# Projection pieces in two neighbouring gaps, output additions ahead of normalising, a shorter inverse square root

### What is the reference?

```python
def quat_norm(q, eps=1e-06):
    r, i, j, k = jnp.split(q, 4, axis=-1)
    n = jnp.sqrt(r * r + i * i + j * j + k * k + eps)
    return jnp.concatenate([r / n, i / n, j / n, k / n], axis=-1)
...
q = quat_norm(quat_linear(x, qW, qb))
k = quat_norm(quat_linear(x, kW, kb))
v = quat_linear(x, vW, vb)
scores = jnp.einsum('bthd,bshd->bhts', q_, k_) * scale      # 16 heads of 16
scores = scores + jnp.mean(jnp.sin(J[:T])) * 0.1
attn = jax.nn.softmax(scores, axis=-1)
out = jnp.einsum('bhts,bshd->bthd', attn, v_).reshape(B, T, D)
return quat_linear(out, oW, ob)
...
x = _layernorm(x + attention(x))
x = _layernorm(x + ffn(x))     # shared and 16 routed experts, top 4
```

### What does the change do?

The three projection pieces are each split into two halves of 12 matmuls (two of the four quaternion components each), in neighbouring gaps; the output halves, formerly two gaps apart, are neighbours too, with an empty gap behind each pair. On VectorE the output product is added right behind the inverse root, and normalising follows it. The inverse root, used here and in both layer norms, has two refinements in place of three, the second a quadratic one, with a shifted seed and scaling: ten operations in place of twelve.

```diff
--- before.py
+++ after.py
@@ -48,7 +48,8 @@
 XS = 256.0
 
 
-RSQRT = ("x", "half", "y0", "u1", "v1", "y1", "u2", "v2", "y2", "u3", "v3", "y3")
+RSQRT = ("x", "half", "y0", "u1", "v1", "y1", "u2", "v2", "p2", "y2")
+SEED, FIRST, SHRINK = float(0x5f1ffff9), 2.38924456, 0.703952253
 
 
 def rsqrt(dve, V, S, rnd, last, y, x, u, eps, scale):
@@ -57,18 +58,22 @@
         ins.then_inc(S.sem, 1)
     I32 = mybir.dt.int32
     S.wait(dve, rnd, last)
-    step(V.tensor_scalar(u, x, eps, scale, ALU.add, ALU.mult))
+    step(V.tensor_scalar(u, x, eps, scale * (8.0 / (3.0 * SHRINK)) ** 2, ALU.add, ALU.mult))
     S.wait(dve, rnd, "x")
     step(V.tensor_scalar(y.bitcast(I32), u.bitcast(I32), 1, None, ALU.logical_shift_right))
     S.wait(dve, rnd, "half")
-    step(V.tensor_scalar(y.bitcast(I32), y.bitcast(I32), -1.0, float(0x5f3759df), ALU.mult, ALU.add))
-    for n in (1, 2, 3):
+    step(V.tensor_scalar(y.bitcast(I32), y.bitcast(I32), -1.0, SEED, ALU.mult, ALU.add))
+    for n, shrink in ((1, 1.0), (2, SHRINK * SHRINK)):
         S.wait(dve, rnd, f"y{n - 1}")
         step(V.tensor_tensor(x, y, y, ALU.mult))
         S.wait(dve, rnd, f"u{n}")
-        step(V.scalar_tensor_tensor(out=x, in0=x, scalar=-0.5, in1=u, op0=ALU.mult, op1=ALU.mult))
+        step(V.scalar_tensor_tensor(out=x, in0=x, scalar=-shrink, in1=u, op0=ALU.mult, op1=ALU.mult))
         S.wait(dve, rnd, f"v{n}")
-        step(V.scalar_tensor_tensor(out=y, in0=x, scalar=1.5, in1=y, op0=ALU.add, op1=ALU.mult))
+        if n == 1:
+            step(V.scalar_tensor_tensor(out=y, in0=x, scalar=FIRST, in1=y, op0=ALU.add, op1=ALU.mult))
+    step(V.scalar_tensor_tensor(out=x, in0=x, scalar=10.0 / 3.0, in1=x, op0=ALU.add, op1=ALU.mult))
+    S.wait(dve, rnd, "p2")
+    step(V.scalar_tensor_tensor(out=y, in0=x, scalar=5.0, in1=y, op0=ALU.add, op1=ALU.mult))
 
 
 class Steps:
@@ -223,8 +228,8 @@
         NOG = len(OGROUPS)
 
 
-        PIECES = {1: "qk a", 3: "out 0", 5: "out 0", 7: "qk b", 9: "out 1", 11: "out 1", 13: "v"}
-        PART = {3: 0, 5: 1, 9: 0, 11: 1}
+        PIECES = {0: "qk a", 1: "qk a", 3: "out 0", 4: "out 0", 6: "qk b", 7: "qk b", 9: "out 1", 10: "out 1", 12: "v", 13: "v"}
+        PART = {0: 0, 1: 1, 3: 0, 4: 1, 6: 0, 7: 1, 9: 0, 10: 1, 12: 0, 13: 1}
 
         @block.sync
         def _(sp):
@@ -627,12 +632,12 @@
                         take_qk(u, k, hg % 2)
                         squares(u)
                         inverse_norms(u)
-                        normalise(u, k, 16 * (g + 4))
                     if two:
                         if hg == 2 and k == 0:
                             dve.wait_ge(y_biased, b * ST + ST)
                         add_proj(n, po, two[k])
                     if prep:
+                        normalise(u, k, 16 * (g + 4))
                         low_parts(u, k)
                     if k == 0:
                         scale_next()
```

### Where does the old version spend its time?

One profiled execution on the slowest core, in us unless ns is written; L12 is line 12 of the kernel. 1 busy time (PEld: TensorE's weight loads), 2 busy tenths in 40 slices (PEclk: granted clock), 3 DMA queues, 4 the chain that ended last, 5 costly groups with the idle time before them and its releaser, 6 DMA issues. The chain is left out here.

```text
span 3997.4 us, 86064 instructions
## 1 busy us (share of the span) xinstructions
PE 3724.8 (93%) x28186; PEld 1678.3 (42%) x28314; DVE 3180.4 (80%) x8405; ACT 2499.8 (63%) x3000; POOL 695.3 (17%) x1459
## 2 busy tenths in 40 slices
PE   2799999999999999999999679999999999999998
PEld 1233333223233233233322246666666666666665
DVE  8678878878888888788874378888888888888887
ACT  0699989899899899899999533333333333333332
POOL 3232333233233323332331000000000000000000
PEclk7899999999999999999999889999999999999999
DMA  3333333333333333333331210000000000000000
GB/s 76 69 67 67 67 78 78 68 67 78 72 63 78 73 76 61 75 78 69 65 75 38 57 27 19 21 21 21 21 21 21 21 21 21 21 21 16 21 21 16
DMA packets 498022, 195.10 MB, mean 49 GB/s; under 512 B 412752, under 2 KB 497376, under 8 KB 497632
## 3 DMA queue, kind: packets, MB, share of 16 engines
q1 hardware_dynamic: 490544, 187.49, 20.8%
q10 hardware_dynamic: 7088, 3.02, 0.3%
HBM read 56.25 MB, written 33.55 MB: 22 GB/s over the span
## 5 line engine op out<-in xcount | busy, mean ns | idle before, releaser
L409 ACT ACTIVATE prob<-psS 128x1024 f32<-128x1024 f32 x2048 | 1950.4, 1025 | 293.8 <-PE psS L704 279.3
L716 PE MATMUL psO<-prob,v_stat 128*32 128x512 f32 x8192 | 1095.8, 607 | 3.9 <-ACT prob L409 2.5
L1010 ACT ACTIVATE sig<-psG,unscale 128x512 f32<-128x512 f32 x384 | 263.9, 687 | 1099.2 <-PE psG L1294 1099.2
L704 PE MATMUL psS<-qk 64*128 64x512 f16 x4096 | 766.3, 386 | 119.8 <-ACT prob L409 35.3
L704 PEld LDWEIGHTS psS<-qk 64*128 64x128 f16 x4096 | 195.8, 93 | 1206.8 <-ACT prob L409 992.6
L1294 PE MATMUL psG<-xT,w_f 128*128 128x512 f16 x2304 | 561.3, 380 | 18.1 <-DVE w_f L1061 17.9
L1314 PE MATMUL psD<-w_f,hid 128*128 128x256 f16 x4608 | 565.6, 273 | 7.0 <-DVE hid L1072 0.3
L1294 PE MATMUL psU<-xT,w_f 128*128 128x512 f16 x2304 | 561.2, 380 | 0.0
L1314 PEld LDWEIGHTS psD<-w_f,hid 128*128 128x128 f16 x4608 | 450.7, 98 | 128.7 <-DVE hid L1072 0.6
L1161 DVE SCALAR_TENSOR_TENSOR sig<-psG,unscale,sig 128x512 f32<-128x512 f32 x384 | 286.6, 746 | 208.5 <-ACT sig L1010 199.8
L1294 PEld LDWEIGHTS psU<-xT,w_f 128*128 128x128 f16 x2304 | 225.8, 98 | 272.8 <-issue 1.7
(11 more groups left out here) (179 smaller groups left out, 3450.0 us busy)
## 6 DMA issues: line engine op xcount, KB each, us to landing
x_tile<-in_L_attn_x SPq DMA_DIRECT2D x64, 256.0 KB, 3.1
y<-in_L_attn_x SPq DMA_DIRECT2D x16, 1024.0 KB, 6.9
x<-y SPq DMA_DIRECT2D x16, 1024.0 KB, 4.3
xb<-x SPq DMA_DIRECT2D x32, 512.0 KB, 3.8
out<-yb SPq DMA_DIRECT2D x32, 512.0 KB, 2.9
qk<-parts SPq DMA_TRANSPOSE x128, 4.5
xT<-x_parts SPq DMA_TRANSPOSE x64, 3.7
w_f<-in_L_ffn_gate_w SPq DMA_DIRECT2D x2, 512.0 KB, 13.3
```

The costliest lines, as they stand in the source:

```text
L409: nc.scalar.activation(prob[:, n % 8, :], psS[:, n % 2, :], ACT.Exp, scale=DH ** -0.5 / (QS * QS)).then_inc(exp_done, 1)
L704: mm = pe.matmul(psS[:, n % 2, 512 * e:512 * e + 512], qk[r, par, 1, pair, P * s:P * s + P], qk[r, par, 0, pair, 512 * h:512 * h + 512], s ...
L716: mm = pe.matmul(psO[32 * j:32 * j + 32, h, :], vstat[:, s, j].rearrange("p a d -> p (a d)"), prob[:, (4 * s + 2 * h + j // 2) % 8, 512 * ...
L1010: nc.scalar.activation(sig[:, c % 2, :], psG[:, c % 2, :], ACT.Sigmoid, scale=unscale[:, 0:1]).then_inc(sig_done, 1)
```

### How fast was the old version?

| what | value |
|---|---|
| measured median | 3996.0 us |
| the profiled execution's own time, its span | 3999.08 us, 3997.4 us |
| busy over the span: PE, DVE, ACT, POOL | 93%, 80%, 63%, 17% |
| 1100 to 1600 us (attention): PE, DVE, ACT busy | 479.96, 411.84, 456.33 of 500 us |
| 50 to 150 us (mostly prologue): PE, DVE, ACT busy | 41.77, 82.58, 21.73 of 100 us |
| 2400 to 3900 us (feed-forward): PE, DVE, ACT busy | 1490.17, 1251.81, 483.38 of 1500 us |
| refinement operations of the inverse root (L67, L69, L71), 128 x 128 | 292, 295, 292 ns each |

### Faster or slower?

The kernel now needs 1.6% less time.

The kernel after takes 3930.75 us (median; 3929.68 to 3937.11), the kernel before 3995.66 us in the same comparison: a ratio of 0.9841, 95% interval 0.9828 to 0.9853, 65 us less. The profiled execution after took 3930.72 us, with a span of 3929.0 us against 3997.4 us before (the profiled execution before, 3999.08 us, lies 3.4 us above its median, so the spans differ by 68.4 us and the medians by 65).

A forecast was written before the change was run, and what follows sets the result against it. ScalarE's exponentials and TensorE were taken to share the attention loop's limit. Net 0.35 to 0.85 us in 60 groups (20 to 50 us, middle 36) plus about 4 us in the prologue gave 3956 us, range 3925 to 3990.

The forecast's parts named there:

- The split: Attention loop, projection pieces: halves cut ScalarE's idle from 0.79 to 0.4 to 0.5 us a piece, 0.3 to 0.4 saved.
- 0.56 to 0.72 us of excess: Attention loop: time by which a projection piece's two halves together overrun ScalarE's pairs of exponentials, 0.28 to 0.36 us each.
- 0.16 to 0.3 us of buffer: Attention loop: part of a whole piece's 0.95 us excess that did not show as ScalarE idle, where 0.79 did.
- the loss at the output halves: Attention loop: output halves that become neighbours lose 0.1 to 0.2 us each pair, 0.35 us a group.
- the feed-forward half is TensorE's (99% busy) and gains nothing: Feed-forward part: TensorE sets its time, so the shorter inverse root saves nothing there.
- The prologue: Prologue, VectorE 82% busy: the root's two fewer dependent operations of 0.3 us save about 4 us over eight tiles.
- VectorE's order: Attention loop: addition ahead of normalising; about 2.0 us off VectorE's way to it, so v opens earlier without waiting.
- The way by which the prediction saw the time end slower: Attention loop: opening halves wait 0.6 us for VectorE in three pieces, losing 108 us, some 4060 us; chance of slower 0.07.

### Why was the prediction right?

The forecast was 3956 us within 3925 to 3990; 3930.75 us was measured, near the low end of the range. Direction and main mechanism were right, and the gain of 65 us was put at 40. The main cause is the split of the projection pieces, together with a VectorE that frees their PSUM tile in time: the attention loop went from 2212.2 to 2159.4 us, 52.7 of the 68.4 us by which the span shrank.

**The split was sized nearly right.** The prediction said that ScalarE's idle of 0.79 us at a whole piece would fall to 0.4 to 0.5 us, because two halves exceed two pairs of exponentials by less than the whole piece exceeds its own. The trace after shows 0.25 + 0.25 us. A saving of 0.29 us (0.3 to 0.4 was forecast), three pieces in 60 groups, is 52 us: all of the loop's gain. The whole trace says the same: 2065 activations into prob, the exponentials among them, take 2103.9 us before and 2103.5 us after, while the idle stretches of 0.05 to 1 us between them add up to 148.0 us before and 95.0 us after, 53 us less. The prediction's sums do not quite follow from their own terms: 0.56 to 0.72 us of excess less 0.16 to 0.3 us of buffer leaves 0.26 to 0.56 us, of which it took 0.4 to 0.5; and 0.9 to 1.2 us saved less 0.2 to 0.4 us lost is 0.5 to 1.0 us a group, 30 to 60 us in 60 groups, where it wrote 20 to 50.

**The step that failed is the loss at the output halves.** The prediction charged 0.1 to 0.2 us for each pair of output halves that became neighbours, 0.35 us a group or 21 us, without working it out from rows. No such idle is there: ScalarE runs ten exponentials without a break over both halves (0.65 and 0.59 us). The step from one psO product to the next around the second output half takes 1.96 us (1017.66 to 1019.62), 0.04 more than the 1.92 us that ScalarE needs for two exponentials; around a projection half it takes 2.19 us (1011.65 to 1013.84), 0.27 more. At the first output half TensorE is the one that waits: its next weight load for a score product stands 0.39 us for ScalarE. Of the 25 us between forecast and result this term is 21, the feed-forward part 10 and the prologue 1, while the split gave 52 us in place of about 60.

**The second failed step is "the feed-forward half is TensorE's (99% busy) and gains nothing".** It gained 10.3 us, and the wait behind it came from VectorE. The root of the layer norm is twelve operations of 128x4, 0.16 us each and 0.20 apart; it stands ahead of the next chunk's sigmoid operation in VectorE's queue, and further on in that queue stands the operation that frees the buffer for TensorE's product psC. With two operations fewer the sigmoid operation starts 0.65 us earlier relative to the sigmoid before it in one tile and 0.40 us in the next (0.26 of the 0.65 us is a gap inside the old chain that the new one does not have; its cause is open). TensorE's product then starts 0.43 and 0.17 us earlier in turn, 9.6 us in 32 tiles. That the root is the cause is shown: with the root alone changed the feed-forward part took 1649.6 us, and with the old root under the other two parts 1660.8. The busy share did not show this wait. From 2420 to 3880 us TensorE is shown idle for 9.6 of 1460 us, which looks like the gain, but only 3.7 us stand before psC; the other 5.9 are 112 gaps of 0.05 us at places where the trace has a weight load of psC but no matmul of it. The Trainium skill's page Perfetto Trace Analysis, under "Tensor Engine Instruction (MATMUL, LD_WEIGHTS)", calls VectorE strict FIFO. The trace agrees: the operation whose sigmoid was ready at 2972.29 started at 2974.74, when the normalising was through.

**The prologue was right:** 4 us forecast, 5.4 measured; with the root alone changed it was 5.2.

**VectorE's order was rightly called important, and is worth more than it looked.** The prediction expected no wait at the earlier opening of v because the root and normalising no longer stand in front of the addition with their full length. That holds: 0.56 us are to spare after the change. Taking the help away shows how narrow it is: the change with the old order took 3951.0 us (loop 21.8 us longer), with the old root 3960.7 us (loop 16.5 us longer), and with both old, that is the new placement alone, 4040.8 us, slower than before. There TensorE stood 1.47 us in each group for VectorE's addition. So the parts do not add up: root alone earns 14 us, the placement alone loses 45, and the three together earn 65. The way by which the prediction saw the time end slower (4060 us, if the opening halves of all three pieces wait about 0.6 us each for VectorE) comes near what happens without the other two parts, though there the wait is one of 1.47 us, at v.

What stays open: the new order without the new placement was not run. In the kernel before, TensorE's matmuls show no wait for the addition in the loop and its weight loads only 1.0 us, so little would be expected of it. Nor was the split run without the neighbouring output halves; that the loop's gain is the split's rests on ScalarE's idle in the traces.

### What carries over to other kernels?

In this kernel a filler longer than the slack of its gap cost about the difference each time, and cutting it up helped only as far as the engine that must free its buffer kept up: when a piece opens a gap earlier, first move everything that need not stand ahead of the freeing operation behind it. Before writing that nothing can be gained in a stage where the limiting engine is 99% busy, compare the start times of the same product from tile to tile, because a short wait that repeats can be larger than the idle shown (0.42 against 0.26 us here); a chain of tiny operations in another engine's queue can be its source. Parts of a change that look like side matters should be taken out one at a time, since the part meant to help can lose alone.

### What was not expected of the hardware?

Operations on 128x4 elements took 0.16 to 0.17 us on VectorE, starting every 0.20 us in a dependent chain, and the refinement operations of the same kind on 128x128 0.29 us, starting every 0.33 us: 32 times the elements cost 1.7 times the time. So between these two sizes the count of operations sets the length of the chain far more than their size does. The Trainium skill's page Perfetto Trace Analysis says under "Identifying the Most-Contended Engine" that matmul busy share is not a good measure of how close TensorE is to roofline. The trace agrees as far as it goes: of the 9.6 us that TensorE was shown idle only 3.7 stood at the product whose wait made the stage 10.3 us longer.
